# Six units of the shared expert leave the end of the relu attention and run in the second router stage

## The chip, the cores and the metric

The kernel runs on one core of a Trainium2 chip. A core has a matrix engine (TensorE, PE in the profile, with its weight loads listed as PEld), a vector engine (VectorE, DVE), an activation engine (ScalarE, ACT), GpSimd (POOL) and an engine that only issues transfers (SyncE, SP). Each works through its own list of instructions in order, and they wait for one another through semaphores. The metric is the device time of one execution in microseconds (us): 1750.35 us for the kernel before, the median of three runs (1750.02 to 1752.46).

## The reference, cut to what matters

4096 tokens of 192 numbers pass an embedding, a softmax attention, a mixture of eight experts of which one is chosen per token, a linear attention with relu features, and a second mixture of experts of which two are chosen, with a shared expert beside them that every token passes. This last part is what the change is about:

```
h = h + L1_attn(layernorm(h))              # relu attention, ends in out @ w_proj.T
x = layernorm(h)
logits = x @ w_router.T                     # 8 numbers per token
choose 2 of 8 by softmax(logits) + bias
routed = sum over the chosen e of  c_e * (silu(x @ Wg_e.T) * (x @ Wu_e.T)) @ Wd_e.T
shared = (silu(x @ sg.T) * (x @ su.T)) @ sd.T        # for every token, 384 hidden columns
h = h + routed + shared
```

## The kernel before

The tokens are cut into eight chunks of 512. The program is a row of stages, and each engine has a program of its own in each. A stage begins on an engine when all engines have left the one before. Three stages matter here.

**The relu attention and its close** (`relu_attention_and_close`, from L1673). Most of it is a loop over the chunks. Behind the loop the last three chunks are closed, which the source calls C5, C6 and C7. For each of them TensorE makes the attention's output (`outputs`, L2210), VectorE divides it, TensorE transposes it (`transpose_rows`, L2219), ScalarE copies the transpose (L2012), TensorE projects it (`project_out`, L2246 and L2247), VectorE adds it to the hidden state `h` and takes the statistics (L1871, L116), ScalarE takes a square root (L2004), VectorE normalises (L133), TensorE transposes the normalised chunk (`transpose_x2`, L2219 again), ScalarE copies it into `sh_xt` (L2018), and TensorE computes the logits (`compute_logits`, L2258 and L2259). The order of these steps is written out by hand, one list for each engine. The projections' and logits' results go to a ring of four PSUM banks, and three further banks are kept for the shared expert.

**The second router stage** (`route`, from L1070). From L1230 on VectorE walks a long chain: softmax, two times the best of eight experts, the place of every chosen pair in the experts' blocks. TensorE counts with two products in the middle (`ranks`, L1164 and L1165). Then VectorE writes 64 pairs of comparison rows (L1291 and L1293), up to 16 pairs ahead, and TensorE multiplies each pair into a table (`table`, L1171). VectorE reads the table (L1304 to L1312) and the stage is over. The expert weights are loaded in the meantime.

**The experts** (`experts`, from L1315). Units of the shared expert are done at its start and at its end.

A **unit** of the shared expert is one chunk and one third (128) of the 384 hidden columns; there are 24 in all, numbered by chunk and third. It consists of `shared_up` on TensorE (L1014 to L1017, eight passes of 512 columns into two banks), `shared_silu` on ScalarE (L1040), a product of the two halves, and `shared_down` on TensorE (L1029, four products of 128 by 192). After the third unit of a chunk the sum is added to `h`. In the close the product and the addition are VectorE's (L1049, L1060). In the router stage ScalarE copies the second half out of PSUM (L1202) and GpSimd multiplies (L1143); ScalarE copies the sum (L1210) and GpSimd adds it (L1150). Units 0 to 5 (chunks 0 and 1) stand in the close, 6 to 11 in the router stage, and 12 to 14 at the start of the experts. In the router stage TensorE's program is a loop over the units: the next unit's `shared_up`, this unit's `shared_down`, then `ranks` once behind the second unit, and from the fourth unit on a share of the 64 table products. `until` (L1189) deals out these shares evenly over the units that are left.

Of the kernel before, what the change touches and what calls it, by code (L numbers as in the profile page):

```python
# [48 lines left out]
F0, F1 = 512, 384  # L49
START = 1  # L50
CHUNKS = NT // CT
SHARED_IN_CLOSE = 2
SHARED_IN_ROUTE = 4
SHARED_AHEAD = 5

# [908 lines left out]
class SharedExpert:  # L964
# [22 lines left out]
    def banks(self, n):  # L987

        return (6, 7, 4) if n < SHARED_IN_CLOSE * self.PARTS else (1 + n % 2, 3 + n % 2, 5)

    def multiplied(self, n, depth=2):

        if n < SHARED_IN_CLOSE * self.PARTS:
            depth = 1
# [40 lines left out]
def shared_silu(nc, act, s, n):  # L1035

    sh, ps = s.shared, s.psum
    act.wait_ge(sh.gate_ps, START + n + 1)
    act.wait_ge(sh.g_done, START + n - 1 if n else START)
    nc.scalar.activation(sh.silu[:, n % 2, :], ps[:, sh.banks(n)[0], :], ACT.Silu).then_inc(sh.silu_done, 1)  # L1040

def shared_product(nc, dve, s, n):

    sh, ps = s.shared, s.psum
    dve.wait_ge(sh.silu_done, START + n + 1)
    dve.wait_ge(sh.up_ps, START + n + 1)
    dve.wait_ge(sh.down_done, START + n - 1 if n else START)
    nc.vector.tensor_tensor(sh.g[:, n % 2, :], sh.silu[:, n % 2, :], ps[:, sh.banks(n)[1], :], ALU.mult  # L1049
                            ).then_inc(sh.g_done, 1)  # L1050

def shared_add(nc, dve, s, chunk):

    sh, ps = s.shared, s.psum
    y = sh.banks(chunk * sh.PARTS)[2]
    dve.wait_ge(sh.down_done, START + sh.PARTS * (chunk + 1))
    for half in range(2):
        tiles = s.h[:, chunk * CT + 2 * half:chunk * CT + 2 * half + 2, :]
        nc.vector.tensor_tensor(tiles, tiles, ps[:, y + half, 0:2 * D].rearrange("p (t d) -> p t d", d=D),  # L1060
                                ALU.add).then_inc(sh.y_copied, 1)
# [8 lines left out]
def route(nc, a, s, layer, k_top):  # L1070
# [4 lines left out]
    with ExitStack() as ctx:  # L1075
        new_sem = s.semaphores

        def sb(name, shape, dt=F32):
# [42 lines left out]
             ("chain", "shifted", "exps", "chosen", "ranks", "bias", "table_row", "table")}  # L1121
        shared_units = s.shared.units(SHARED_IN_CLOSE, SHARED_IN_ROUTE) if layer == 1 else ()
        CHUNK0 = SHARED_IN_CLOSE
        block = ctx.enter_context(nc.Block(no_gpsimd_drain=True))
# [548 lines left out]
def relu_attention_and_close(nc, a, s, y_rows):  # L1673
# [6 lines left out]
    with ExitStack() as ctx:  # L1680
# [147 lines left out]
        def _(dve):  # L1828
# [126 lines left out]
            statistics2(C5)  # L1955
            read_context(B - 1)
            normalise2(C5)
            shared_product(nc, dve, s, 0)
            divide(C6)
            shared_product(nc, dve, s, 1)  # L1960
            divide(C7)
            add_out(C6)
            statistics2(C6)
            shared_product(nc, dve, s, 2)
            normalise2(C6)
            shared_add(nc, dve, s, 0)
            add_out(C7)
            statistics2(C7)
            shared_product(nc, dve, s, 3)
            normalise2(C7)  # L1970
            shared_product(nc, dve, s, 4)
            shared_product(nc, dve, s, 5)
            shared_add(nc, dve, s, 1)

        @block.scalar
        def _(act):
            nc.scalar.activation(first_root[:], s.ident[:, 0:1], ACT.Sqrt)

            def root(c):
                u = c % 2  # L1980
                act.wait_ge(var, START + c + 1)
                nc.scalar.activation(std[:, u], var_eps[:, u], ACT.Sqrt).then_inc(ln_std, 1)

            def copy_xt(c, w):
                act.wait_ge(xt_full, START + 2 * c + w + 1)
                nc.scalar.copy(xt[:, c % 2, w, :], ps[:, PS_X, :]).then_inc(xt_done, 1)

            def copy_qk(c):
                for r in range(3):
                    unit = ("qk", c, r)  # L1990
                    act.wait_ge(*full(unit))
                    nc.scalar.activation(qk[:, c % 2, r, :], ps[:, bank(unit), :], ACT.Identity,
                                         bias=half_bias[:, r:r + 1], scale=NORM).then_inc(ring_free[bank(unit)], 1)

            def copy_v(c):
                for i in range(2):
                    unit = ("v", c, i)
                    act.wait_ge(*full(unit))
                    nc.scalar.copy(v[:, c % 2, i].rearrange("p n d -> p (n d)"), ps[:, bank(unit), 0:2 * D]
                                   ).then_inc(ring_free[bank(unit)], 1)  # L2000

            def root2(c):
                act.wait_ge(var2, START + c + 1)
                nc.scalar.activation(std2[:], var_eps2[:], ACT.Sqrt).then_inc(std2_done, 1)  # L2004

            def copy_rows(c):
                if c >= 2:
                    act.wait_ge(*full(("po", c - 2, 1)))
                for i, dst in enumerate((rows_ta[:, c % 2, :], rows_tb[0:DB, c % 2, :])):
                    unit = ("rows", c, i)  # L2010
                    act.wait_ge(*full(unit))
                    nc.scalar.copy(dst, ps[0:(P, DB)[i], bank(unit), :]).then_inc(ring_free[bank(unit)], 1)  # L2012

            def copy_x2(c):
                for w in range(2):
                    unit = ("x2", c, w)
                    act.wait_ge(*full(unit))
                    nc.scalar.copy(sh.xt[:, w, c * CHUNK:(c + 1) * CHUNK], ps[:, bank(unit), :]  # L2018
                                   ).then_inc(ring_free[bank(unit)], 1)

            def copy_logits(c):
                unit = ("lg", c, 0)
                act.wait_ge(*full(unit))
                nc.scalar.copy(s.logits[:, c * CT:(c + 1) * CT, :],
                               ps[:, bank(unit), 0:CT * E].rearrange("p (t e) -> p t e", e=E)
                               ).then_inc(ring_free[bank(unit)], 1)

            act.wait_ge(halved, START + 1)
            root(0)
            copy_xt(0, 0)  # L2030
            copy_xt(0, 1)
            root(1)
            copy_qk(0)
            copy_v(0)
            copy_xt(1, 0)
            copy_xt(1, 1)
            for c in range(CHUNKS):
                if c + 1 < CHUNKS:
                    copy_qk(c + 1)
                if c + 2 < CHUNKS:  # L2040
                    root(c + 2)
                if c >= 3:
                    root2(c - 3)
                    copy_x2(c - 3)
                if c + 1 < CHUNKS:
                    copy_v(c + 1)
                if c + 2 < CHUNKS:
                    copy_xt(c + 2, 0)
                if c >= 2:
                    copy_rows(c - 2)  # L2050
                if c % 2:
                    b = c // 2
                    act.wait_ge(accumulated, START + b + 1)
                    nc.scalar.copy(ctx_t[:].rearrange("p n c -> p (n c)"), ps[:, PS_C, 0:3 * P]).then_inc(ctx_copied, 1)
                if c + 2 < CHUNKS:
                    copy_xt(c + 2, 1)
                if c >= 3:
                    copy_logits(c - 3)
            shared_silu(nc, act, s, 0)
            root2(C5)  # L2060
            copy_x2(C5)
            shared_silu(nc, act, s, 1)
            copy_rows(C6)
            copy_logits(C5)
            shared_silu(nc, act, s, 2)
            copy_rows(C7)
            root2(C6)
            shared_silu(nc, act, s, 3)
            copy_x2(C6)
            root2(C7)  # L2070
            shared_silu(nc, act, s, 4)
            copy_logits(C6)
            copy_x2(C7)
            shared_silu(nc, act, s, 5)
            copy_logits(C7)

        @block.tensor
        def _(pe):
# [213 lines left out]
            pe.wait_ge(sh.loaded, START + 16 * sh.LOADS)  # L2292
            pe.wait_ge(xt_done, START + 2 * CHUNKS)
            pe.wait_ge(ctx_copied, START + B)
            shared_up(nc, pe, s, 0)
            turn_context(B - 1)
            transpose_x2(C5)
            outputs(C6)
            for slot in range(FEWER, SLOTS):
                pe.wait_ge(ring_free[slot], START + taken[slot])  # L2300
            shared_down(nc, pe, s, 0)
            shared_up(nc, pe, s, 1)
            outputs(C7)
            transpose_rows(C6)
            compute_logits(C5)
            shared_down(nc, pe, s, 1)
            shared_up(nc, pe, s, 2)
            project_out(C6)
            transpose_rows(C7)
            shared_down(nc, pe, s, 2)  # L2310
            shared_up(nc, pe, s, 3)
            project_out(C7)
            transpose_x2(C6)
            shared_down(nc, pe, s, 3)
            shared_up(nc, pe, s, 4)
            compute_logits(C6)
            transpose_x2(C7)
            shared_down(nc, pe, s, 4)
            shared_up(nc, pe, s, 5)
            compute_logits(C7)  # L2320
            shared_down(nc, pe, s, 5)

class Stores:
# [250 lines left out]
```

## Time and profile before

| | us |
|---|---|
| median of three runs | 1750.35 |
| the profiled execution's own time | 1753.65 |
| its span, first to last instruction | 1751.9 |
| TensorE busy | 1569.1 |
| VectorE busy | 1088.5 |
| ScalarE busy | 626.0 |
| GpSimd busy | 433.9 |

The profile is of one execution. Times in it count from the start of the span. A row of the timeline has its start, its length, the engine, the line, what it writes and reads, and how many records were merged; brackets hold the idle time of that engine before the row and who ended it.
### The profile page before, as it was taken

The numbers are of one execution on the slowest core, as the hardware profiler recorded it, in microseconds if no ns is written. First come the engines' busy times: TensorE is split into PE (matmuls) and PEld (weight loads), VectorE is DVE, ScalarE is ACT, GpSimd is POOL, SyncE is SP. The second block draws the span as 40 slices with busy tenths as digits, with TensorE's granted clock in tenths as the row PEclk, the third lists the DMA queues.
The fourth block names the chain that finished last, engine by engine and source line by source line (L and its number), as shares of the span: only waits on it lengthen the run. The fifth ranks groups of instructions, "written<-read, shape, count | busy, mean of one in ns | idle before, by whom it ended". The sixth has DMA issues, their size and how long they took to land. (4 is left out here: it accounts for less than half of the span.)

```text
span 1751.9 us, 28567 instructions
## 1 busy us (share of the span) xinstructions
PE 1569.1 (90%) x8907; PEld 839.3 (48%) x8965; DVE 1088.5 (62%) x2478; ACT 626.0 (36%) x851; POOL 433.9 (25%) x521
## 2 busy tenths in 40 slices
PE   5879999999999998776999947999989889999997
PEld 3421222222222221765666624676865656666664
DVE  5978999999899980475333355745524933333336
ACT  2411777776777677210111111121123112222111
POOL 5661000000000000002555442000000236666640
PEclk9865999999999999776999968998989789999999
DMA  2550011011111100811111121000003201111117
GB/s 80 154 162 14 26 37 37 22 35 36 29 37 36 37 1 8 236 45 45 38 43 40 36 72 31 10 10 10 20 10 105 75 26 52 53 53 49 49 39 220
DMA packets 67225, 92.84 MB, mean 53 GB/s; under 512 B 12246, under 2 KB 52377, under 8 KB 66121
## 3 DMA queue, kind: packets, MB, share of 16 engines
q1 hardware_dynamic: 54856, 66.67, 13.1%
q0 software_dynamic: 12288, 25.18, 5.0%
q8 instruction: 41, 0.67, 0.2%
q14 instruction: 40, 0.32, 0.1%
HBM read 61.82 MB, written 29.98 MB: 52 GB/s over the span
## 5 line engine op out<-in xcount | busy, mean ns | idle before, releaser
L585 DVE TENSOR_REDUCE sa_half_max<-psum 128x1 f32<-128x512 f32 x768 | 490.3, 685 | 35.2 <-PE psum L690 29.3
L642 ACT ACTIVATE sa_probs<-psum 128x1024 f32<-128x1024 f32 x384 | 371.9, 1021 | 136.8 <-PE psum L680 95.5
L680 PE MATMUL psum<-q_stack,k_stack 97*128 97x512 bf16 (+1 forms) x711 | 198.8, 387 | 11.0 <-ACT sa_probs L642 6.8
L713 PE MATMUL psum<-sa_probs,sa_v_ext 128*32 128x512 f32 x1536 | 206.9, 611 | 0.9 <-ACT sa_probs L642 0.6
L690 PE MATMUL psum<-k_stack,q_stack 64*128 64x512 bf16 x768 | 183.5, 413 | 11.9 <-PEq L185 8.5
L1615 PE MATMUL psum<-w_e_up_a,ex_xt 128*128 x448 | 171.7, 526 | 0.0
L690 PEld LDWEIGHTS psum<-k_stack,q_stack 64*128 64x128 bf16 x768 | 41.3, 93 | 269.6 <-DVE sa_half_max L585 154.8
L1465 ACT ACTIVATE ex_silu<-psum 128x384 f32<-128x384 f32 (+1 forms) x112 | 59.3, 529 | 291.7 <-PE psum L1615 289.1
L1505 DVE COPY ex_to_rows<-slot_rows 128x2 uint32 (+1 forms) x56 | 12.5, 223 | 212.9 <-DMA y_rows<-ex_y,ex_to_rows 117.7
L1631 PE MATMUL psum<-w_e_down,ex_g_t 128*128 x752 | 137.3, 334 | 0.5 <-DVE ex_g_t L1497 0.5
L1631 PEld LDWEIGHTS psum<-w_e_down,ex_g_t 128*128 128x128 f32 x752 | 120.8, 190 | 35.0 <-issue 35.0
L1399 POOL DMA_INDIRECT y_rows<-ex_y,ex_to_rows x112 | 110.7, 988 | 99.3 <-DVE ex_y L1506 71.1
L1490 DVE TENSOR_TENSOR ex_g<-ex_silu,psum 128x384 f32<-128x384 f32 (+1 forms) x112 | 67.1, 602 | 93.1 <-PE psum L1615 81.6
L1368 POOL DMA_INDIRECT ex_x<-x_tokens,ex_tokens x112 | 110.6, 988 | 54.8 <-POOL ex_tokens L1374 39.4
L574 POOL COPY sa_v_ext<-v_nat 128x512 f32 x12 | 7.3, 613 | 430.0 <-PE psum L713 429.6
L1615 PEld LDWEIGHTS psum<-w_e_up_a,ex_xt 128*128 128x128 f32 x448 | 84.0, 191 | 60.2 <-issue 31.8
L680 PEld LDWEIGHTS psum<-q_stack,k_stack 97*128 97x128 bf16 (+1 forms) x768 | 60.7, 98 | 107.3 <-ACT sa_probs L642 51.1
L1608 PE MATMUL psum<-ex_w_b,ex_xt 64*128 64x384 f32 (+1 forms) x448 | 100.3, 567 | 3.3 <-ACT ex_xt L1459 2.5
L1143 POOL TENSOR_TENSOR sh_work<-sh_work 128x512 f32<-128x512 f32 x6 | 8.8, 1459 | 313.3 <-ACT sh_work L1202 311.5
L1459 ACT COPY ex_xt<-psum 128x512 f32<-128x512 f32 x56 | 32.8, 587 | 124.5 <-PE psum L1597 124.5
L1497 DVE COPY ex_g_t<-psum 128x384 f32<-128x384 f32 (+1 forms) x112 | 63.7, 605 | 15.9 <-PE psum L1622 13.4
L1363 POOL COPY ex_w_b<-w_e_up_b 128x384 f32 (+1 forms) x112 | 61.6, 550 | 15.9 <-PE psum L1608 9.2
(290 smaller groups left out, 2190.1 us busy)
## 6 DMA issues: line engine op xcount, KB each, us to landing
q_stack<-qk_parts SPq DMA_DIRECT2D x144, 64.0 KB, 2.1
k_stack<-qk_parts SPq DMA_DIRECT2D x144, 64.0 KB, 2.1
attn<-y_rows SPq DMA_DIRECT2D x24, 384.0 KB, 4.5
qk_parts<-qk_split SPq DMA_DIRECT2D x16, 384.0 KB, 3.0
x_tokens<-x SPq DMA_DIRECT2D x16, 384.0 KB, 2.6
qk_parts<-qk_split SPq DMA_DIRECT2D x16, 192.0 KB, 4.1
w_e_down<-e_down SPq DMA_DIRECT2D x1, 3072.0 KB, 33.6
out<-h SPq DMA_DIRECT2D x8, 384.0 KB, 4.1
```

Source lines behind the costliest of these rows:

```text
L585: nc.vector.tensor_reduce(half_max[:, g, hd, qt, half:half + 1], slot, AX.X, ALU.max).then_inc(ring_free[r], 1)
L642: nc.scalar.activation(probs[:, st % 2, 2 * pair:2 * pair + 2, :], ps[:, 2 * pair:2 * pair + 2, :], ACT.Exp, scale=SCALE0).then_inc(exp_do ...
L680: last = nc.tensor.matmul(ps[:, hd, :], kst[rows, g, hd, kt * P:(kt + 1) * P], qst[rows, g, hd, half * HALF:(half + 1) * HALF], start=True ...
L690: last = nc.tensor.matmul(ps[:, 4 + r, :], qst[rows, g, hd, qt * P:(qt + 1) * P], kst[rows, g, hd, half * 512:(half + 1) * 512], start=Tru ...
L713: last = nc.tensor.matmul(ps[hd * W:(hd + 1) * W, OUT, :], v_ext[:, g, kt, hd, :], probs[:, st % 2, hd, :], start=(kt == 0), stop=(kt == T ...
L1368: pool.indirect_dma_start(out=x[:, u, :], out_offset=None, in_=x_tokens, in_offset=bass.IndirectOffsetOnAxis(ap=tokens[:, u:u + 1], axis=0 ...
L1399: pool.indirect_dma_start(out=y_rows, out_offset=bass.IndirectOffsetOnAxis(ap=to_rows[:, u:u + 1], axis=0), in_=y[:, u, :], in_offset=None ...
L1490: nc.vector.tensor_tensor(g[:, u, :], silu[:, u, :], ps[:, PS_UP + u, 0:F], ALU.mult).then_inc(g_done, 1)
L1497: nc.vector.tensor_copy(g_t[:, u, :], ps[:, PS_G + u, 0:F]).then_inc(g_t_done, 1)
L1608: last = nc.tensor.matmul(ps[:, bank + u, 0:F], xt[rows_of, u, v, :], w_b[rows_of, u, :], start=True, stop=False)
L1615: nc.tensor.matmul(ps[:, bank + u, 0:F], xt[:, u, v, :], w.up(u, v), start=False, stop=True).then_inc(done, 1)
L1631: last = nc.tensor.matmul(ps[:, PS_Y, u * D:(u + 1) * D], g_t[:, u, c * P:(c + 1) * P], w.down(u, c), start=(c == 0), stop=(c == FC - 1))
```

## The change

`SHARED_IN_CLOSE` goes from 2 to 0. All calls of the shared expert leave the close, on VectorE, ScalarE and TensorE. As the router stage takes the units from `SHARED_IN_CLOSE` to `SHARED_IN_ROUTE`, it now has twelve, 0 to 11, where it had six, and the same loop deals the table products out over nine shares in place of three. All units now use the banks that those of the router stage used. The three banks kept free in the close stay unused there.

```
-SHARED_IN_CLOSE = 2
+SHARED_IN_CLOSE = 0
 ...
             normalise2(C5)
-            shared_product(nc, dve, s, 0)
             divide(C6)
-            shared_product(nc, dve, s, 1)
             divide(C7)
 ...
-            shared_silu(nc, act, s, 0)
             root2(C5)
             copy_x2(C5)
-            shared_silu(nc, act, s, 1)
             copy_rows(C6)
 ...
-            shared_up(nc, pe, s, 0)
             turn_context(B - 1)
             transpose_x2(C5)
             outputs(C6)
 ...
-            shared_down(nc, pe, s, 0)
-            shared_up(nc, pe, s, 1)
             outputs(C7)
 ...
             compute_logits(C7)
-            shared_down(nc, pe, s, 5)
```

On TensorE in the close, from the turn of the last context (`ra_ctx_t`) to the outputs of C7 (`ra_q_feat`), this stood before:

```order
L2193 MATMUL psum<-ident,ra_ctx_t 128x128 x3
L2219 MATMUL psum<-ident,x_1 128x128 x8
L2210 MATMUL psum<-ra_context,ra_q_feat 128x102 x24
L1029 MATMUL psum<-sh_down,sh_work 128x192 x4
L1014 MATMUL psum<-sh_xt,sh_up_a 128x512
L1015 MATMUL psum<-sh_xt,sh_up_a 128x512
L1016 MATMUL psum<-sh_xt,sh_up_b 128x512
L1017 MATMUL psum<-sh_xt,sh_up_b 128x512
L2210 MATMUL psum<-ra_context,ra_q_feat 128x102 x24
```

And this stands there now (L2210 has become L2196, L2219 L2205, L2193 L2179):

```order
L2179 MATMUL psum<-ident,ra_ctx_t 128x128 x3
L2205 MATMUL psum<-ident,x_1 128x128 x8
L2196 MATMUL psum<-ra_context,ra_q_feat 128x102 x48
L2205 MATMUL psum<-ident,attn 128x128
L2205 MATMUL psum<-ident,attn 64x128
```

A `shared_down` and a `shared_up` between the two sets of outputs are gone, and so the two follow one another; the same happens at five more places.

On TensorE in the router stage, from the first share of table products (L1171) to the end, this stood before:

```order
L1029 MATMUL psum<-sh_down,sh_work 128x192 x4
L1171 MATMUL psum<-attn 128x72 x21
L1014 MATMUL psum<-sh_xt,sh_up_a 128x512
L1015 MATMUL psum<-sh_xt,sh_up_a 128x512
L1016 MATMUL psum<-sh_xt,sh_up_b 128x512
L1017 MATMUL psum<-sh_xt,sh_up_b 128x512
L1029 MATMUL psum<-sh_down,sh_work 128x192 x4
L1171 MATMUL psum<-attn 128x72 x21
L1029 MATMUL psum<-sh_down,sh_work 128x192 x4
L1171 MATMUL psum<-attn 128x72 x22
```

Now the last of nine shares read:

```order
L1171 MATMUL psum<-attn 128x72 x7
L1014 MATMUL psum<-sh_xt,sh_up_a 128x512
L1015 MATMUL psum<-sh_xt,sh_up_a 128x512
L1016 MATMUL psum<-sh_xt,sh_up_b 128x512
L1017 MATMUL psum<-sh_xt,sh_up_b 128x512
L1029 MATMUL psum<-sh_down,sh_work 128x192 x4
L1171 MATMUL psum<-attn 128x72 x7
L1029 MATMUL psum<-sh_down,sh_work 128x192 x4
L1171 MATMUL psum<-attn 128x72 x8
```

The shares of 21, 21 and 22 have become eight of 7 and one of 8, each behind a unit; between the first and the last share there were one `shared_up` and two `shared_down`, and there are now seven `shared_up` and eight `shared_down`.

## Rows read from the trace of the kernel before

**Rows 1.** Busy time by stage: the close behind the loop, and the router stage.

```profile
1270.06:1342.09 72.03, 60.71 (x316) 45.35 (x316) 23.90 (x85) 19.30 (x31) 0.00 (x0) 0.89 0.05 17
1342.09:1402.67 60.58, 52.78 (x228) 36.35 (x228) 51.58 (x186) 11.11 (x19) 12.79 (x8) 0.81 0.42 117
```

**Rows 2.** Timeline of TensorE in the close.

```profile
1270.06 1.12 PE L1014 MATMUL psum<-sh_xt,sh_up_a 128*128 128x512 f32 x2
...
1274.54 0.63 PE L2193 MATMUL psum<-ident,ra_ctx_t 128*128 128x128 f32 x3
...
1280.33 1.97 PE L2219 MATMUL psum<-ident,x 128*128 128x128 f32 x8 [5.16 <-DVE x L133]
...
1288.82 1.49 PE L1029 MATMUL psum<-sh_down,sh_work 128*128 128x192 f32 x8
...
1290.14 1.02 PE L1014 MATMUL psum<-sh_xt,sh_up_a 128*128 128x512 f32 x2
...
1293.01 5.60 PE L2210 MATMUL psum<-ra_context,ra_q_feat 128*128 128x102 f32 x48
...
1298.45 1.04 PE L2219 MATMUL psum<-ident,attn 128*128 128x128 f32 x8
...
1299.32 0.29 PE L2258 MATMUL psum<-wr_a,sh_xt 128*128 128x8 f32 x2
...
1301.76 2.66 PE L1029 MATMUL psum<-sh_down,sh_work 128*128 128x192 f32 x8
...
1307.71 0.59 PE L2246 MATMUL psum<-wo_a,ra_rows_ta 128*128 128x192 f32 x2
...
1310.43 1.04 PE L2219 MATMUL psum<-ident,attn 128*128 128x128 f32 x8
...
1313.78 1.57 PE L1029 MATMUL psum<-sh_down,sh_work 128*128 128x192 f32 x8 [2.31 <-DVE sh_work L1049]
...
1324.22 1.54 PE L1029 MATMUL psum<-sh_down,sh_work 128*128 128x192 f32 x8 [2.40 <-DVE sh_work L1049]
```

**Rows 3.** Timeline of VectorE and ScalarE at the end of the close.

```profile
1320.97 0.56 DVE L1871 TENSOR_TENSOR h<-h,psum 128x384 f32<-128x384 f32 x1 [0.75 <-PE psum L2247]
...
1325.39 1.25 DVE L133 TENSOR_SCALAR x<-h,ra_mv,ra_tmp 128x192 f32<-128x192 f32 x4
...
1332.02 1.07 ACT L2018 COPY sh_xt<-psum 128x512 f32<-128x512 f32 x2 [0.73 <-PE psum L2219]
...
1338.74 0.19 ACT L2024 COPY logits<-psum 128x32 f32<-128x32 f32 x1 [1.94 <-PE psum L2259]
...
1340.68 1.02 DVE L1060 TENSOR_TENSOR h<-h,psum 128x384 f32<-128x384 f32 x2 [3.17 <-PE psum L1029]
```

**Rows 4.** Busy time by stretch; the third figure from the end is the clock.

```profile
1302.20:1305.40 3.20, 3.20 (x9) 2.68 (x9) 0.00 (x0) 0.00 (x0) 0.00 (x0) 0.50 0.02 5
1306.00:1339.00 33.00, 28.29 (x144) 20.03 (x143) 13.33 (x46) 11.51 (x18) 0.00 (x0) 1.00 0.08 25
```

**Rows 5.** Timeline of the router stage: table products, units, GpSimd.

```profile
1369.19 9.22 PE L1171 MATMUL psum<-attn 128*128 128x72 f32 x42 [2.97 <-DVE attn L1293]
...
1378.20 2.01 PE L1014 MATMUL psum<-sh_xt,sh_up_a 128*128 128x512 f32 x2
...
1383.61 1.32 POOL L1143 TENSOR_TENSOR sh_work<-sh_work 128x512 f32<-128x512 f32 x1 [16.02 <-ACT sh_work L1202]
1383.63 1.35 DVE L1293 TENSOR_SCALAR attn<-block_f,ro_place_block,row_up 128x72 f32<-128x72 f32 x1
1383.70 4.80 PE L1171 MATMUL psum<-attn 128*128 128x72 f32 x42
...
1388.35 1.51 PE L1029 MATMUL psum<-sh_down,sh_work 128*128 128x192 f32 x8
...
1400.28 0.28 DVE L1304 TENSOR_SCALAR ro_empty<-psum,ro_pad_row 128x72 f32<-128x72 f32 x1
```

**Rows 6.** All instructions of L1291: shortest, median and longest in ns.

```profile
L1291 DVE TENSOR_SCALAR attn<-slot_f,ro_place_slot x96: 268/276/1894, 792.4 to 1397.9; 128x128 f32<-128x128 f32 x96
```

More of the change, by code:

```diff
@@ L51 @@
 CHUNKS = NT // CT
-SHARED_IN_CLOSE = 2
+SHARED_IN_CLOSE = 0
 SHARED_IN_ROUTE = 4
@@ L1957, in _ @@
             normalise2(C5)
-            shared_product(nc, dve, s, 0)
             divide(C6)
-            shared_product(nc, dve, s, 1)
             divide(C7)
@@ L1963, in _ @@
             statistics2(C6)
-            shared_product(nc, dve, s, 2)
             normalise2(C6)
-            shared_add(nc, dve, s, 0)
             add_out(C7)
             statistics2(C7)
-            shared_product(nc, dve, s, 3)
             normalise2(C7)
-            shared_product(nc, dve, s, 4)
-            shared_product(nc, dve, s, 5)
-            shared_add(nc, dve, s, 1)
         @block.scalar
@@ L2058, in _ @@
                     copy_logits(c - 3)
-            shared_silu(nc, act, s, 0)
             root2(C5)
             copy_x2(C5)
-            shared_silu(nc, act, s, 1)
             copy_rows(C6)
             copy_logits(C5)
-            shared_silu(nc, act, s, 2)
             copy_rows(C7)
             root2(C6)
-            shared_silu(nc, act, s, 3)
             copy_x2(C6)
             root2(C7)
-            shared_silu(nc, act, s, 4)
             copy_logits(C6)
             copy_x2(C7)
-            shared_silu(nc, act, s, 5)
             copy_logits(C7)
@@ L2294, in _ @@
             pe.wait_ge(ctx_copied, START + B)
-            shared_up(nc, pe, s, 0)
             turn_context(B - 1)
@@ L2300, in _ @@
                 pe.wait_ge(ring_free[slot], START + taken[slot])
-            shared_down(nc, pe, s, 0)
-            shared_up(nc, pe, s, 1)
             outputs(C7)
@@ L2305, in _ @@
             compute_logits(C5)
-            shared_down(nc, pe, s, 1)
-            shared_up(nc, pe, s, 2)
             project_out(C6)
             transpose_rows(C7)
-            shared_down(nc, pe, s, 2)
-            shared_up(nc, pe, s, 3)
             project_out(C7)
             transpose_x2(C6)
-            shared_down(nc, pe, s, 3)
-            shared_up(nc, pe, s, 4)
             compute_logits(C6)
             transpose_x2(C7)
-            shared_down(nc, pe, s, 4)
-            shared_up(nc, pe, s, 5)
             compute_logits(C7)
-            shared_down(nc, pe, s, 5)
 class Stores:
```

## The prediction

> **What bounds the kernel now.** I read the busy time by stage first, because the change touches two stages and leaves the rest as it is. In the close, from the end of the loop to the router's first instruction, TensorE is busy 60.71 of 72.03 us and VectorE 23.90; in the router stage TensorE is busy 52.78 of 60.58 us and VectorE 51.58 [rows 1]. The reader is to see that the first stage is TensorE's and that in the second the two are close. The timeline then says who waits for whom. In the close TensorE runs nearly through; the waits are 5.16 us for the normalised chunk C5 at 1280.33, and twice for a shared product, 2.31 and 2.40 us [rows 2]. In the router stage TensorE waits: the first table product comes at 1369.19 after 2.97 us idle for VectorE's rows, and the first 21 (42 records) take until 1378.20, 0.429 us each, while the next 21, whose rows lay ready, take 1383.70 to 1388.35, 0.221 us each [rows 5]. So the router stage is bound by VectorE's chain, and TensorE has room in it. How much is the question: six units leave a stage where they cost their full length and enter one with some room.
>
> **The close.** A `shared_up` at full clock takes from 1290.14 to 1293.01, 2.87 us, and a `shared_down` from 1288.82 to 1290.14, 1.32 us [rows 2]: a unit is 4.19 us, six are 25.1. Two of the six also meet the slow clock: the first `shared_up` takes from 1270.06 to 1274.54, 1.6 us more than the others, and the `shared_down` and `shared_up` between 1301.76 and 1307.71 take 5.95 in place of 4.19, 1.8 more [rows 2]. The two waits for a shared product (4.7 us) go with the units. At the end, the last logits are copied at 1338.74, but the stage runs on to 1341.70 with the last `shared_down` and the addition [rows 3]; beyond the 1.32 counted, 1.7 us go. Removed: 25.1 + 1.6 + 1.8 + 4.7 + 1.7 = 34.9 us.
>
> Now what is late next. The wait for C5 stays as long as it is: the normalisation stands behind the turned context, which comes 4.48 us earlier together with everything else. But three waits that a unit filled come into the open. TensorE transposes a chunk and needs ScalarE's copy of it; after the transposes of 0.9 us two copies end about 1.1 us later [rows 3]. That happens for C7's rows, for C6's normalised chunk and for C7's: 3 x 1.1 = 3.3. And the path from the added projection to the normalised chunk, 1320.97 to 1326.64 [rows 3], 5.7 us with a load of ScalarE's table and a shared product in it and by my estimate 5.0 without, is covered by a projection (2.72, from 1307.71 to 1310.43 [rows 2]) or by transposes, a copy and logits; walking both chains step by step leaves 0.4 us open before C6 and 1.0 before C7. Bounds for the pair: 0 and 10 us (nothing covers it); I take 1.4, as the covering work stands in the rows. So 34.9 - 4.7 = 30.2 us come off at the clock of the rows.
>
> The clock takes some back. After eight transposes and the logits of C5 (1298.45 to 1301.76), TensorE was granted half clock, 1.2 GHz, from 1302.2 to 1305.4, although it did not pause [rows 2, 4]. In the changed close the last ten us on TensorE are transposes, logits and waits, with no unit between. Their work is 2 x (0.9 + 2.44) = 6.7 us; I let 4.0 of it run at half clock, which costs 4.0, and 0.6 at the outputs of C6, which follow the 5.16 us wait with less dense work before them. Bounds: 0, and 27.2 if all that is left there ran at half (outputs 2 x 5.44, projections 2 x 2.72, logits 3 x 2.44, transposes 4 x 0.9 [rows 2]). I take 4.6, near the low end, since the stretch from 1306 to 1339 kept the full clock through two sets of logits and the two waits for shared products [rows 4]. The close: -30.2 + 4.6 = -25.6 us.
>
> **The router stage.** Up to the first table product nothing changes: before it come `shared_up` five times and `shared_down` four times, with `ranks` in the same place, and on GpSimd four products and one addition, as now. That is 27.1 us (1342.09 to 1369.19). Then 7 products wait for rows, 7 x 0.429 = 3.0. From there every step has a unit (4.19) and 7 table products at 0.221 (1.55), 5.74 us, in which VectorE could write 13 pairs, less what GpSimd takes from it; so TensorE becomes the bound. Seven such steps are 40.2, the last `shared_down` and 8 products 3.1. After its wait TensorE starts at half clock again: the unit from 1378.20 to 1383.70 took 5.50 in place of 4.19 [rows 5], 1.3 more. Behind the last table product VectorE needs 0.3 to start, and 2.39 from 1400.28 to the end of the stage [rows 1, 5]; the addition of chunk 3, which GpSimd now does during this, may stall it: I take 0.5 between 0 and 1.6 (the longest L1291, 1.89, less the median, 0.28 [rows 6]). Sum: 27.1 + 3.0 + 40.2 + 3.1 + 1.3 + 2.7 + 0.5 = 77.9 against 60.6: +17.3 us, that is six units of 25.1 with 8 us of them in TensorE's former waits.
>
> What moves beside it: six products and two additions leave VectorE in the close, where it has room [rows 1]. GpSimd gets six products (1.32 each [rows 5]) and two additions, ScalarE six silus, six copies and four copies of sums; between a unit's `shared_up` and its `shared_down` TensorE does another `shared_down`, 7 table products and the next `shared_up`, 1.32 + 1.55 + 2.87 = 5.7 us, and GpSimd's 1.32 with ScalarE's two operations before it fit into that. SP's queue has the same loads. Both stages before and the experts behind are as they were.
>
> Where GpSimd and VectorE meet, the row at 1383.63 shows a comparison of 1.35 us beside GpSimd's product of 1.32 that started just before it [rows 5]; the comparisons of L1291 have a median of 0.28 and a longest of 1.89 [rows 6]. The Trainium skill, page "SBUF — State Buffer", section "Who interferes with whom", says why: the two share a pair of ports, whichever starts first holds it for its whole instruction, and the other stands still. By that rule all six new products and two additions are VectorE's loss, which matters only as long as VectorE is the bound; the rival below that has it so is priced from the rows.
>
> **The sum.** -25.6 + 17.3 = -8.3 us. The profiled execution took 1753.65 us with a span of 1751.9; it would come to 1745.4. That execution lies 3.3 above the median of the runs, and the difference does not depend on that: 1750.35 - 8.3 = 1742.0.
>
> **Rivals.**
> - The clock costs nothing in the close. For it: the full clock between 1306 and 1339 in spite of two waits. Against it: the half clock after the logits of C5 [rows 4]. -30.2 + 17.3 = -12.9: 1737.5. Chance 0.18.
> - VectorE stays the bound of the router stage. Six products at 1.35 - 0.28 = 1.07 and two additions at 1.6 [rows 5, 6] lengthen it by 9.6 us: -25.6 + 9.6 = -16.0, 1734. Against it: TensorE's own work from the first table product on adds up to more. Chance 0.05.
> - The units move at their full price. If TensorE finds no room (table products at 0.429 to the end, as they would if rows came just in time, or waits for GpSimd's product in each step), the router grows by 25.1 or a little more, and -25.6 + 25.1 = -0.5: 1750, no change. For it: a share of only 7 products gives VectorE less lead. Against it: VectorE has 5.7 us for 7 pairs. Chance 0.13.
> - Slower: half clock in the close. With the dense units gone, TensorE works in short stretches between waits from 1280 on, and the clock stays down. Of the 27.2 us that are left there, each us at half costs one; from 12.9 us on the change is slower. With 18 us of it: -30.2 + 18 + 17.3 = +5.1, 1755.5. For it: the half clock after the logits [rows 4]. Against it: the outputs and projections are dense, and follow one another without units. The Trainium skill, "TensorE: Matmul & The Clock Gate", section "HAM oscillation", tells of a kernel whose bursts of matmuls, parted by waits, started at the low clock each time; the waits left here are shorter than there but many. Chance 0.09.
> - The forecast takes the rest, 0.55, with a range of its own of 1738 to 1746.
>
> **How the numbers follow.** This measurement can tell about 0.2% (3.5 us) from no change. The forecast, the first and the second rival are faster (0.78, less 0.03 for the forecast's upper edge); the third is within 0.2% (0.13, with 0.02 of that edge); the fourth slower (0.09, with 0.01). So faster 0.75, same 0.15, slower 0.10. The range goes from 1736 (clock kept, with a little more room in the router stage) to 1750 (the units at nearly full price); below and above it about 0.08 and 0.12 remain.
>
> **What would show it.** Right: the stretch from the last logits in the loop to the router's first instruction shrinks from 72 to about 46 us, with waits for L133 and for ScalarE's copies on TensorE; the router stage takes about 78, TensorE without waits after the first seven table products, and VectorE waiting for L1171. Half clock shows in the last us of the close. Wrong: a clock of 0.50 through the outputs and projections, TensorE waiting for L1143 at L1029, or VectorE still busy without a break to the end of the router stage.

## The result, and the profile after

The changed kernel takes 1744.22 us (median of six runs, 1739.76 to 1745.28) against 1750.18 for the kernel before, measured with it (1748.05 to 1752.46). The ratio is 0.9956 with a 95% interval of 0.9940 to 0.9973: 0.27 to 0.60% faster. Timed once more beside the last experiments it came to 1741.22 us and 0.9941 (0.9924 to 0.9958). 1742.0 was forecast, 8.3 us less than before; the first ratio stands for 7.7 less and its medians for 6.0, the medians of the second timing for 10.2.

The profiled execution took 1744.49 us, its span was 1742.8. Executions differ by some us in work ahead of the close: in two profiles of the changed kernel the loop's last logits end at 1270.15 and at 1264.27. So I compare the two stages by their own length. The first view is busy time by stage (length of the stretch, then PE, PEld, DVE, ACT and POOL with their counts, clock, DMA share, GB/s): the close, then the router stage, of the changed kernel.

```profile
1270.15:1315.03 44.88, 35.15 (x220) 33.13 (x220) 17.89 (x75) 6.72 (x18) 0.00 (x0) 0.78 0.08 27
1315.03:1394.28 79.25, 73.56 (x324) 44.89 (x324) 56.42 (x186) 19.27 (x35) 23.98 (x16) 0.93 0.32 90
```

Against [rows 1] the close went from 72.03 to 44.88, 27.2 us less, and the router stage from 60.58 to 79.25, 18.7 more; together 8.5 less. In the second profile of this kernel the two lengths are 44.87 and 79.24, so between these two profiles the stages agree within 0.01 us, where the start of the close had moved by 5.88:

```profile
1264.27:1309.14 44.87, 35.14 (x220) 33.12 (x220) 17.88 (x75) 6.72 (x18) 0.00 (x0) 0.78 0.09 27
1309.14:1388.38 79.24, 73.57 (x324) 44.88 (x324) 56.38 (x185) 19.26 (x35) 23.94 (x16) 0.93 0.32 90
```

In the close TensorE is now idle for 9.7 us (44.88 less 35.15); in the router stage it is busy 73.56 of 79.25, and its clock is 0.93 in place of 0.81.

The timeline of TensorE in the close shows the waits that were covered:

```profile
1275.85 1.97 PE L2205 MATMUL psum<-ident,x 128*128 128x128 f32 x8 [5.16 <-DVE x L133]
1277.62 12.81 PE L2196 MATMUL psum<-ra_context,ra_q_feat 128*128 128x102 f32 x96
...
1290.26 1.04 PE L2205 MATMUL psum<-ident,attn 128*128 128x128 f32 x8
...
1298.46 0.56 PE L2232 MATMUL psum<-wo_a,ra_rows_ta 128*128 128x192 f32 x2 [1.14 <-ACT ra_rows_ta L2004]
...
1301.55 1.09 PE L2205 MATMUL psum<-ident,x 128*128 128x128 f32 x8 [0.24 <-DVE x L133]
...
1303.75 0.36 PE L2244 MATMUL psum<-wr_a,sh_xt 128*128 128x8 f32 x2 [1.10 <-ACT sh_xt L2010]
...
1307.25 1.97 PE L2205 MATMUL psum<-ident,x 128*128 128x128 f32 x8 [0.52 <-DVE x L133]
...
1310.22 0.56 PE L2244 MATMUL psum<-wr_a,sh_xt 128*128 128x8 f32 x2 [0.99 <-ACT sh_xt L2010]
```

The wait for C5 is still 5.16 us, as in [rows 2]; five others came into the open, 1.14 + 0.24 + 1.10 + 0.52 + 0.99 = 3.99 us. The transposes at 1307.25 last 1.97 and those at 1301.55 1.09: the clock fell between them, and stayed low into the router stage. Of the two rows that follow, the first says so (third figure from the end):

```profile
1305.50:1319.30 13.80, 11.70 (x36) 8.34 (x37) 4.84 (x14) 4.43 (x7) 0.00 (x0) 0.51 0.30 98
1351.00:1390.00 39.00, 39.00 (x212) 27.03 (x211) 26.60 (x88) 8.85 (x19) 12.43 (x9) 1.00 0.00 1
```

The second of these rows is the router stage from the end of the first unit that follows a share of table products: TensorE busy without a gap at full clock for 39 us, VectorE for 26.60 of them. Who waits for whom has turned round, which the timeline of the router stage shows (compare [rows 5], where TensorE waited):

```profile
1342.07 3.25 PE L1171 MATMUL psum<-attn 128*128 128x72 f32 x14 [2.98 <-DVE attn L1293]
...
1345.11 2.01 PE L1014 MATMUL psum<-sh_xt,sh_up_a 128*128 128x512 f32 x2
...
1351.79 1.68 PE L1171 MATMUL psum<-attn 128*128 128x72 f32 x14
...
1357.63 1.68 PE L1171 MATMUL psum<-attn 128*128 128x72 f32 x14
...
1391.62 0.29 DVE L1304 TENSOR_SCALAR ro_empty<-psum,ro_pad_row 128x72 f32<-128x72 f32 x1 [5.13 <-PE psum L1171]
```

TensorE still waits 2.98 us for the first rows; from then on VectorE waits, 5.13 us for the last table product alone, and 8.8 us in six waits before that, as the view of L1291 says:

```profile
L1291 DVE TENSOR_SCALAR attn<-slot_f,ro_place_slot x96: 268/278/877, 792.1 to 1384.1; 128x128 f32<-128x128 f32 x96
...
  PE psum L1171: 8.8, 6
```

### The profile page after: what moved, and what is told of

Its sections match the earlier page's. It is cut to its first block and busy times, and to the rows that moved or that the text cites. A ratio compares the mean times of both kernels' runs of the same rounds, so it can differ in the third digit from the quotient of the medians.

```text
span 1742.8 us, 28632 instructions
## 1 busy us (share of the span) xinstructions
PE 1562.7 (90%) x8964; PEld 830.7 (48%) x8965; DVE 1086.5 (62%) x2468; ACT 621.5 (36%) x854; POOL 445.3 (26%) x529
## 5 line engine op out<-in xcount | busy, mean ns | idle before, releaser
L680 PE MATMUL psum<-q_stack,k_stack 97*128 97x512 bf16 (+1 forms) x768 | 205.8, 387 | 8.2 <-ACT sa_probs L642 6.7
L1143 POOL TENSOR_TENSOR sh_work<-sh_work 128x512 f32<-128x512 f32 x12 | 16.4, 1367 | 305.4 <-ACT sh_work L1202 298.2
```

The costliest lines, as they stand in the source:

```text
L680: last = nc.tensor.matmul(ps[:, hd, :], kst[rows, g, hd, kt * P:(kt + 1) * P], qst[rows, g, hd, half * HALF:(half + 1) * HALF], start=True ...
```

## The experiments

My theory: a unit costs its full length in the close; the router stage has room only ahead of the first table product, and behind it TensorE is the bound. The rivals are an even price per unit; VectorE or GpSimd as the bound; and, for what the clock takes, a fall through the waits against a fall through the light work itself.

**late_table.** The first share of table products stands one unit later.

```
-                    elif i > RANKS_AFTER + 1:
-                        until = KT * (i - RANKS_AFTER - 1) // (len(shared_units) - RANKS_AFTER - 2)
+                    elif i > RANKS_AFTER + 2:
+                        until = KT * (i - RANKS_AFTER - 2) // (len(shared_units) - RANKS_AFTER - 3)
```

> The changed kernel with one edit: the first share of table products stands one unit later, behind the fifth unit in place of the fourth (eight shares of 8 in place of nine of 7). Theory: the router stage has room only up to the first table product, whose rows come 27.1 us after the start; in the changed kernel TensorE waits 3.0 us for them, does 7 products at 0.43 in place of 0.22 (1.5 us) and the unit behind at half clock (2.3 us). With one more unit ahead of them all of this goes but about 1 us: 5 to 6 us faster than the changed kernel, 1738 to 1739. Rival: the end of the router stage is set by the sum of work on VectorE and GpSimd, and the wait only moves: 1744. Second rival: the wait goes but the clock falls elsewhere: 1741.

Measured: 1737.78 us, 0.9917 (0.9900 to 0.9934) of the kernel before. By stage:

```profile
1273.50:1319.02 45.52, 35.67 (x221) 33.71 (x220) 18.00 (x76) 6.66 (x18) 0.00 (x0) 0.78 0.08 27
1319.02:1392.37 73.35, 70.02 (x324) 43.23 (x324) 59.93 (x185) 19.25 (x35) 24.20 (x16) 0.98 0.35 97
```

The router stage is 5.9 us shorter than in the changed kernel (73.35 for 79.25), with a clock of 0.98 for 0.93. TensorE's wait is down to 0.64:

```profile
1346.88 1.01 PE L1171 MATMUL psum<-attn 128*128 128x72 f32 x8
1348.52 1.71 PE L1171 MATMUL psum<-attn 128*128 128x72 f32 x8 [0.64 <-DVE attn L1293]
```

So the room ahead of the first table product was not used up by the change, and the rivals, that the wait or the low clock only move, are out in this profile. The close was 0.6 us longer in it, so the two stages together gain 5.3. By whole runs the gain is less sure: the interval lies below that of the changed kernel's first timing (0.9940 to 0.9973) and overlaps that of the second (0.9924 to 0.9958).

**split3.** Half of the change: units 0 to 2 remain in the close as before, 3 to 5 go.

```
-SHARED_IN_CLOSE = 2
+SHARED_IN_CLOSE = 1
 ...
-            shared_up(nc, pe, s, 3)
-            shared_down(nc, pe, s, 3)
 ...                        # the same for 4 and 5, and their silus and products
```

> Half of the change: units 0 to 2 stay at their places in the close, with VectorE's products, and only 3 to 5 go to the router stage, which has nine. Theory: the three that go save about 13.5 us in the close and cost about 6 in the router stage, since the room there (8 us) takes half of them; the three that the full change moves beyond these pay their full length of 4.2 us in both stages: within 2 us of the changed kernel, about 1744 to 1746. Rival: every unit costs 3.1 us in the router stage and 4.5 in the close, first or last: 1748.4, halfway between before and after. Second rival: VectorE, not TensorE, bounds the router stage with nine units: 1743 or less.

Measured: 1746.44 us, 0.9971 (0.9959 to 0.9984).

```profile
1273.22:1334.00 60.78, 50.07 (x269) 40.65 (x268) 20.80 (x81) 13.67 (x25) 0.00 (x0) 0.82 0.06 20
1334.00:1401.51 67.51, 61.56 (x276) 38.50 (x276) 55.54 (x186) 15.18 (x27) 18.44 (x12) 0.90 0.37 106
```

In the router stage the first three units cost 6.9 us (67.51 - 60.58) and the next three 11.7 (79.25 - 67.51): the room takes half of the first three, as I held, and the even price of 3.1 is out. So is VectorE as the bound, which was to give 1743 or less. But the close falls unevenly too, which I had not expected: 11.3 us for units 3 to 5 (72.03 - 60.78) and 15.9 for 0 to 2 (60.78 - 44.88). With units 3 to 5 gone the waits behind them are open at once and the last logits run at half clock, while the wait for unit 2's product remains; the following rows are TensorE's timeline in this run.

```profile
1316.93 1.57 PE L1029 MATMUL psum<-sh_down,sh_work 128*128 128x192 f32 x8 [2.31 <-DVE sh_work L1049]
...
1323.09 0.36 PE L2251 MATMUL psum<-wr_a,sh_xt 128*128 128x8 f32 x2 [1.10 <-ACT sh_xt L2014]
...
1326.21 1.97 PE L2212 MATMUL psum<-ident,x 128*128 128x128 f32 x8 [0.55 <-DVE x L133]
```

The two uneven prices cancel, so that half of the change gives about half of its gain (4.3 of 8.5 us in the two stages). The whole came out 0.4 us above my 1744 to 1746, and the price in the close behind that number was wrong.

**up0_wait.** Unit 0's `shared_up` alone goes back into the close, behind the turned context.

```
             turn_context(B - 1)
+            shared_up(nc, pe, s, 0)
             transpose_x2(C5)
```

(Its two banks are 6 and 7, and the router stage begins with the second unit's `shared_up`.)

> The changed kernel with the shared_up of unit 0 alone moved back into the close, behind the turn of the last context, where TensorE waits 5.16 us for the normalised chunk C5. Theory: it fills that wait and costs nothing there even at half clock (about 5.0 us); it keeps the clock from staying low through the transposes and outputs behind (0.9 and 1.7 us at stake, I expect about 2 of them back); in the router stage TensorE reaches the two counting products 2.9 us earlier or more, for which VectorE waits 6.2 us, so all behind them moves up: 4 to 5 us faster than the changed kernel, 1739 to 1740. Rival: the clock does not depend on it: 1741. Second rival: what is taken out of the router stage ahead of the first table product only lengthens the wait for it: 1742 to 1744.

Measured: 1744.27 us, 0.9956 (0.9938 to 0.9974), as the changed kernel; my 1739 to 1740 was missed.

```profile
1272.98:1319.53 46.55, 42.06 (x228) 36.59 (x228) 18.08 (x75) 6.62 (x18) 0.00 (x0) 0.73 0.08 26
1319.53:1396.81 77.28, 71.58 (x316) 43.84 (x316) 57.96 (x186) 19.26 (x35) 23.93 (x16) 0.92 0.33 92
1279.70:1290.30 10.60, 10.60 (x97) 10.60 (x97) 2.59 (x6) 1.07 (x2) 0.00 (x0) 1.00 0.11 35
1295.20:1307.80 12.60, 11.56 (x42) 10.67 (x40) 6.78 (x25) 1.17 (x3) 0.00 (x0) 0.50 0.10 31
```

The router stage gains 2.0, less than the 2.9 taken out of it. TensorE's wait for the first table rows is 2.99 us, as before the edit (2.98), so what was taken out did not only lengthen that wait. In the close the outputs now run at full clock (third row); transposes, outputs and logits of C5 are done 20.6 us after the loop's end in place of 23.4. But then the clock falls at 1294.7, behind the logits of C5, and stays low through both projections (fourth row), which the changed kernel did at full clock. The close is 1.7 longer. In this profile the loss where the clock fell outweighed the gain where the wait was filled.

**busy_close.** Four products whose result is not used, one in each wait at the end of the close.

```
+            def keep_busy():
+                nc.tensor.matmul(ps[:, PS_C, :], s.ident[:], sh.xt[:, 0, 0:CHUNK], start=True, stop=True)
 ...
+            keep_busy()
             project_out(C7)
             transpose_x2(C6)
+            keep_busy()
             compute_logits(C6)
+            keep_busy()
             transpose_x2(C7)
+            keep_busy()
             compute_logits(C7)
```

> The changed kernel with four added products of 128x512 into an unused bank (0.86 us each at full clock, their result is not used), one in each of the four waits at the end of the close: ahead of the projection of C7, the logits of C6, the transposes of C7 and the logits of C7. Theory: the waits between the short steps let the clock fall at 1305.5; with them filled it stays, the last logits and transposes take 2.4 and 1.0 us in place of 4.2 and 1.8, and the router stage starts at full clock (2 us): 3 to 5 us faster than the changed kernel, 1739 to 1741, in spite of 3.4 us more work. Rival: it is the logits and transposes themselves, not the waits, that let it fall: 1744 to 1745, with the same half clock from about 1305. Second rival: the added work costs what it lasts beyond the waits: 1745 to 1746.

Measured: 1741.17 us, 0.9948 (0.9932 to 0.9965).

```profile
1265.82:1309.32 43.50, 37.00 (x228) 32.94 (x228) 17.98 (x75) 6.72 (x18) 0.00 (x0) 0.84 0.09 28
1309.32:1386.43 77.11, 71.43 (x324) 44.28 (x324) 57.40 (x186) 19.26 (x35) 24.04 (x16) 0.96 0.33 92
1290.60:1293.90 3.30, 3.30 (x14) 3.10 (x13) 1.28 (x3) 0.00 (x0) 0.00 (x0) 0.53 0.00 0
1294.50:1333.00 38.50, 35.50 (x149) 20.84 (x147) 26.57 (x78) 13.20 (x25) 9.81 (x6) 1.00 0.66 178
```

In this profile the clock holds from 1294.5 through the last logits and the start of the router stage (fourth row), and the two stages are 3.5 us shorter than in the changed kernel, as expected. The whole runs do not tell the two kernels apart: the intervals overlap. It had fallen once before, behind the logits of C5 (third row), where there was no wait to fill.

**after_again, late_busy, all_three.** The changed kernel once more; the late share with the four added products; and both with unit 0's `shared_up` in the wait for C5 (added products in bank 4). The edits are those above; in all_three unit 0 uses banks 6 and 7, as in up0_wait.

> The changed kernel itself once more, as the measure for the two kernels that run beside it on the same chip: 0.9956 of the kernel before, as in its first timing; if the first timing was a chance of the clock's phase, between 0.993 and 0.998.

> The changed kernel with the late first share of table products and the four added products in the waits of the close (two earlier edits together). Theory: the two losses stand in different stages, so they add up: close about 44, router stage 77.1 - 5.9 = 71 us, 9 to 10 us less than the changed kernel in the two stages together, 1733 to 1736. Rival: with the full clock at its start the router stage reaches the table products before their rows again, and the wait comes back: router stage 73 to 75, 1737.

> The same with the shared_up of unit 0 in the wait for chunk C5 as well. Theory: the outputs run at full clock (2.8 us less up to the logits of C5, as in the trace of that edit alone), and the waits behind are filled, so the clock cannot be lost again as it was there; the router stage loses 2.9 us of TensorE's work and the counting products come 2.9 us earlier: close about 41, router stage about 68, 1727 to 1731. Rival: the clock falls at another place and takes back what the first part gives, as with that edit alone: 1733 to 1736.

Measured, in this order: 1741.22 us, 0.9941 (0.9924 to 0.9958); 1738.11, 0.9917 (0.9898 to 0.9937); 1734.15, 0.9904 (0.9886 to 0.9922). Both forecasts, 1733 to 1736 and 1727 to 1731, were missed; all_three lies in its rival's 1733 to 1736. By stage, late_busy:

```profile
1271.00:1316.07 45.07, 38.57 (x228) 33.63 (x228) 17.90 (x75) 6.71 (x18) 0.00 (x0) 0.81 0.08 27
1316.07:1390.99 74.92, 71.59 (x324) 43.64 (x324) 59.68 (x185) 19.27 (x35) 24.06 (x16) 0.95 0.34 95
1307.00:1311.50 4.50, 4.50 (x14) 3.27 (x14) 1.05 (x4) 0.56 (x2) 0.00 (x0) 0.50 0.27 87
```

And all_three:

```profile
1267.49:1311.49 44.00, 42.21 (x236) 34.15 (x236) 17.98 (x75) 6.62 (x18) 0.00 (x0) 0.83 0.09 28
1311.49:1384.49 73.00, 69.53 (x316) 42.94 (x316) 59.83 (x186) 19.27 (x35) 24.28 (x16) 0.94 0.35 98
```

My theory that waits let the clock fall, and that filling them keeps it, does not stand. In late_busy TensorE was busy without a gap from 1307 to 1311.5 and ran at half clock, and in all_three the close has a clock of 0.83 although it is busy 42.21 of 44.00 us. Filling held the clock at the end of the close in one profile and not in two others. So the added products gave nothing that can be told beside the late share alone (73.35 and 74.92 in the router stage, 45.52 and 45.07 in the close). all_three is just faster than the changed kernel beside it by the intervals (up to 0.9922 against 0.9924 and more), though not than late_busy, and with 117.0 us in the two stages the shortest; how much of that is unit 0's place and how much the clock's chance stays open, since one profile of each was read.

## Why the prediction was right

**The close** was forecast at -25.6 and gave -27.2. That the removed units, the two waits for shared products and the end behind the last logits go, and that the wait for C5 stays at 5.16, is as in the rows. The waits that come into the open were 3.99 us for the 4.7 taken; the two for VectorE 0.24 and 0.52 for 0.4 and 1.0, the three for ScalarE 1.14, 1.10 and 0.99 for 1.1 each. The rest is the clock: it fell at 1305.5, in the last set but one of logits, where I had let the last 4 us of work run at half. The place was right, but I took one us for each us of work, and the row shows less: the last logits lasted 4.22 us (1310.22 to 1314.44) for 2.60 before (1336.10 to 1338.70). With 0.9 for the transposes and 0.4 for the logits of C6 that is 2.9 for the 4.0 taken; the two sets of outputs cost 0.5 for the 0.6 taken.

**The router stage** was forecast at +17.3 and gave +18.7. The first table product came after 27.04 us (27.1 taken), seven products lasted 3.04 (3.0). The mis-sized term is the unit behind the wait: it took from 1345.11 to 1351.79, 6.68 us where I took 5.50 from [rows 5], as it ran at half clock for longer. The rows of both stretches, the unit before the change and this one, have the clock third from the end:

```profile
1378.20:1383.70 5.50, 5.50 (x17) 2.81 (x18) 5.50 (x28) 1.07 (x2) 0.10 (x1) 0.78 0.00 0
1345.11:1351.79 6.68, 6.68 (x17) 3.02 (x18) 6.21 (x30) 1.07 (x2) 0.09 (x1) 0.64 0.00 0
```

The steps took 5.84 for 5.74, 0.6 in all. The addition on GpSimd at the end cost VectorE 0.3, one row of L1306 of 0.50 for 0.23, where I took 0.5.

**The sum.** That -8.3 comes so near the -8.5 of the two stages is in part luck: the close was off by 1.6 us and the router stage by 1.4, and the two errors cancel.

**The rivals.** VectorE as the bound: out, it waits 13.9 us for L1171. GpSimd did hold it up, as the rival has it: six rows of L1291 lasted about 0.88 us for 0.28 beside products, and two rows of L1293 about 1.83 for 0.30 beside additions, 6.7 us in all where the rival took 9.6, as in these rows of the changed kernel.

```profile
1351.70 1.27 POOL L1143 TENSOR_TENSOR sh_work<-sh_work 128x512 f32<-128x512 f32 x1 [11.23 <-ACT sh_work L1202]
1352.17 0.88 DVE L1291 TENSOR_SCALAR attn<-slot_f,ro_place_slot 128x128 f32<-128x128 f32 x1 [0.85 <-PE psum L1171]
...
1358.77 1.81 POOL L1150 TENSOR_TENSOR h<-h,sh_work 128x768 f32<-128x768 f32 x1
1358.80 1.83 DVE L1293 TENSOR_SCALAR attn<-block_f,ro_place_block,row_up 128x72 f32<-128x72 f32 x1
```

The time that VectorE then waited for TensorE was longer than this, so it did not set the length. Units at their full price: the second three came near it, 11.7 us of 12.6, the first three not. No cost by the clock: out. Half clock through all of the close: out; behind the 5.16 us wait the transposes and the first 2.4 us of the outputs ran at half clock (1275.85 to 1280.00, 0.50), but most of the other outputs (1280.00 to 1290.26, 0.92), the logits of C5 and the projections (1291.13 to 1301.60, 1.00) ran at full clock in this execution, though up0_wait shows that the projections need not.

**What I did not see**: the wait for the first table rows stood in my own sum, 3.0 + 1.5 + 1.3 us of it, and I took it as given; late_table shows, in one profile, that 5.9 us of the 18.7 came from the place of the first share alone. The change left its loop's constants as they fitted six units.

## What to carry to other kernels

Price a move between stages by who waits in each: units are free only as far as the engine that gets them waits ahead of the point where its input comes, and each one more costs nearly its full length (here 11.7 us for three of 12.6). After such a move look at where the filled stage still waits for its first input, and put the moved work ahead of that point: here that gave 5.3 us more, by the two stages, on the 8.5 of the move. Removing filler from a chain of steps that wait for one another gives back less than the time it took up (27.2 us of the 34.9 that I had counted), as the waits it covered open (4.0 us) and TensorE's clock may fall; compare such stages by their own length, since work ahead of them shifted whole executions by 6 us.

## What the runs showed of the hardware

TensorE's clock fell to half where it had no gap: in busy_close from 1290.6 to 1293.9 it was busy for all 3.30 us at 0.53, behind transposes and logits of 8 columns, and in late_busy for all 4.50 us at 0.50. Nor was a gap shortly before needed. In up0_wait TensorE was busy for 16.01 us at full clock up to the fall at 1294.7, and in busy_close for 19.02 us up to the fall at 1290.5 (0.85, as the first part ran at half clock):

```profile
1278.69:1294.70 16.01, 16.01 (x134) 15.84 (x135) 3.46 (x8) 2.32 (x5) 0.00 (x0) 1.00 0.08 26
1271.52:1290.54 19.02, 19.02 (x136) 18.85 (x137) 3.46 (x8) 2.32 (x5) 0.00 (x0) 0.85 0.07 22
```

In the changed kernel the same steps behind the logits of C5 ran at full clock (1291.13 to 1301.60, 1.00). The list of instructions in the close is the same in busy_close and late_busy, and it took 43.50 us in one and 45.07 in the other. What lets the clock fall at one place and not at the other stays open. The logits of 16 recorded matmuls took about 2.6 us at full clock and 4.2 at half.
